# The start of a one-layer language-model tower: order of the first loads, a spare gather, x by parts, the convolution ahead of the third q/k chunk

**Profile.** The page is one execution under the profiler, slowest core; times in us unless marked ns, Lnnn a source line. Parts: engine busy times, 40 slices in busy tenths (PEclk is TensorE's granted clock), DMA queues, the critical chain, the costliest instruction groups (busy, mean ns, idle before and its releaser), DMA issues.

```text
span 91.7 us, 1314 instructions; the slowest of 8 cores (88.5 to 91.7 us)
## 1 busy us (share of the span) xinstructions
PE 80.3 (88%) x451; PEld 65.7 (72%) x452; DVE 62.3 (68%) x115; ACT 43.7 (48%) x94; POOL 50.2 (55%) x75
## 2 busy tenths in 40 slices
PE   5959932999999989999999997999999999998810
PEld 5927712788888758887799976979999877764500
DVE  0162459384559958988999449978468728789860
ACT  4024040854897938657264022224239558568400
POOL 5018739430799987887910340029980900767860
PEclk9999999589999999999999999999999999999998
DMA  0979626979899000000000000000000000030035
GB/s 19 249 202 308 206 75 195 304 247 298 227 297 155 3 0 0 4 0 7 7 0 0 0 0 0 0 0 0 7 0 0 0 0 0 0 114 0 0 135 208
DMA packets 4214, 7.49 MB, mean 82 GB/s; under 512 B 944, under 2 KB 1968, under 8 KB 4208
## 3 DMA queue, kind: packets, MB, share of 16 engines
q1 hardware_dynamic: 3792, 6.76, 26.5%
q0 software_dynamic: 128, 0.26, 1.2%
q10 hardware_dynamic: 288, 0.39, 1.2%
HBM read 6.36 MB, written 1.05 MB: 81 GB/s over the span
## 4 chain that ended last, share of the span: by engine, by line
PE 45%; POOL 15%; DVE 13%; issue 10%; DMA 7%; ACT 5%; DVEq 0%; SPq 0%; POOLq 0%; ACTq 0%
POOL wvo_lo L338 9%; PE acc L651 6%; PE acc L741 6%; PE tr L790 5%; DMA idx<-in_x_idx 5%; DVE ex L1149 4%; PE acc L712 3%; PE acc L764 3%; PE acc L864 3%; DMA xs<-in_emb,idx 3%; PE tok L790 3%; PE acc L817 3%; POOL xs L318 3%; PE acc L809 3%; PE acc L810 3%
## 5 line engine op out<-in xcount | busy, mean ns | idle before, releaser
L338 POOL TENSOR_TENSOR wvo_lo<-raw_vo,wvo_hi 128x512 fp32r<-128x512 f32 x6 | 8.9, 1527 | 4.4 <-ACT wvo_hi L451 4.4
L451 ACT ACTIVATE wqk_hi<-acc 128x512 fp32r<-128x512 f32 x8 | 4.8, 599 | 13.2 <-PE acc L764 6.7
L651 PE MATMUL acc<-zt_hi,qk_hi 128*128 128x256 f32 x32 | 9.2, 286 | 0.0
L651 PE MATMUL acc<-zt_lo,qk_hi 128*128 128x256 f32 x32 | 9.0, 281 | 0.0
L651 PE MATMUL acc<-zt_hi,qk_lo 128*128 128x256 f32 x32 | 9.0, 281 | 0.0
L451 ACT ACTIVATE wqk_hi<-raw_qk 128x1024 fp32r<-128x1024 f32 (+1 forms) x4 | 3.8, 948 | 8.3 <-DMA raw_qk<-in_wqk 8.3
L318 POOL DMA_INDIRECT xs<-in_emb,idx x4 | 4.7, 1176 | 5.1 <-DMA idx<-in_x_idx 4.2
L506 ACT ACTIVATE zt<-tok,bet,gam 128x128 f32<-128x128 f32 x16 | 6.0, 461 | 2.5 <-PE tok L753 2.5
L378 POOL TENSOR_SCALAR raw_qk<-raw_qk 128x512 f32<-128x512 f32 x4 | 2.9, 725 | 7.4 <-issue 7.4
L931 DVE TENSOR_TENSOR wqk_lo<-acc,wqk_hi 128x512 fp32r<-128x512 f32 x8 | 5.3, 671 | 1.8 <-ACT wqk_hi L451 1.8
L764 PE MATMUL acc<-vo_hi,zt_hi 128*128 128x512 f32 x16 | 6.4, 400 | 0.0
(11 more groups left out here) (187 smaller groups left out, 250.2 us busy)
## 6 DMA issues: line engine op xcount, KB each, us to landing
raw_vo<-in_wvo SPq DMA_DIRECT2D x4, 512.0 KB, 8.0
raw_qk<-in_wqk SPq DMA_DIRECT2D x3, 512.0 KB, 6.0
raw_qk<-in_ffn_w SPq DMA_DIRECT2D x1, 1024.0 KB, 8.3
out<-raw_vo SPq DMA_DIRECT2D x3, 256.0 KB, 2.1
raw_qk<-in_wqk SPq DMA_DIRECT2D x1, 256.0 KB, 4.4
raw_qk<-in_wqk ACTq DMA_DIRECT2D x1, 256.0 KB, 4.6
pos_sb<-in_pos SPq DMA_DIRECT2D x1, 256.0 KB, 8.1
fb_bc<-in_ffn_b SPq DMA_DIRECT2D x1, 256.0 KB, 9.2
```

The lines of the kernel that those rows point to most:

```text
L338: pool.tensor_tensor(wvo_lo[:, c, a, :], raw_vo[:, c, a, :], wvo_hi[:, c, a, :].bitcast(F32), ALU.subtract).then_inc(wvo_lo_ready, 1)
L451: return act.activation(dst, src, ACT.Copy, **kw)
L651: ins = pe.matmul(out_ap, l, r, start=(n == 0), stop=(n == len(terms) - 1))
```

**Old kernel.**

| what | value |
|---|---|
| time, median of 3 runs | 95.05 us (93.49 to 95.61) |
| time of the profiled execution | 93.53 us |
| its span on the slowest core | 91.7 us (cores 88.5 to 91.7) |
| busy share of the span, TensorE / VectorE / ScalarE / GpSimd | 88% / 68% / 48% / 55% |
| chain that ended last, shares | TensorE 45%, GpSimd 15%, VectorE 13%, issue 10%, DMA 7%, ScalarE 5% |
| granted TensorE clock, 40 slices of the span, in tenths | 9999999589999999999999999999999999999998 |
| mean DMA rate over the span | 82 GB/s |

**Reference program.**

```python
x = emb_table[sequences] * sqrt(128) + positional_encoding(512, 128)      # 512 tokens x 128
x = transpose(x)                                                         # 128 x 512
xc = causal_conv1d(x, conv_w, taps=3) + conv_b                           # 128 x 512
y0 = concat([x,  einsum('jt,jk->kt', softmax(x over channels), spos0)])
y1 = concat([xc, einsum('jt,jk->kt', softmax(xc over channels), spos1)])
h = concat([y0, y1])                                                     # 512 x 512 per sequence
h = h + attention(layernorm(h))      # its own layernorm, q, k, v, causal softmax, o_proj, residual
h = h + ffn(layernorm(h))            # int8-quantised activations and weights, 512 x 512, bias
```

**Modification.** It alters only the first third of the program. The indices are loaded ahead of the first half chunk of W_q. GpSimd gathers 16 rows into a buffer that nothing reads before it waits for the indices. The sync engine asks for the third q/k chunk (index 2) when GpSimd has passed its last gather; the fourth no longer waits for the last gather to land, and the position matrices are loaded after the third. x is scaled, has its positions added and is transposed in four parts, each as it lands. The high part of the convolution weights is made by ScalarE and the low part by GpSimd; the parts of the position matrices are made later. TensorE does the convolution ahead of the third chunk, and ScalarE copies x out of PSUM ahead of that chunk's high part. The exponentials of both token softmaxes are written to PSUM and not to SBUF.

```diff
--- before.py
+++ after.py
@@ -46,6 +46,7 @@
 WARM_UPS = 34
 QK_ORDER = (2, 3, 0, 1)
 HALF = 2 * P
+REHEARSED = 16
 
 
 def cols(i, n=1):
@@ -66,6 +67,8 @@
 
 
         idx = sb("idx", [P, NT], I32)
+        first_row = sb("first_row", [P, 1], I32)
+        spare = sb("spare", [P, E])
         pos_sb = sb("pos_sb", [P, NT, E])
         ident = sb("ident", [P, P])
         ident_bf = sb("ident_bf", [P, P], BF16)
@@ -146,6 +149,7 @@
         acc = [ctx.enter_context(nc.psum_tensor(f"acc{i}", [P, T], F32)) for i in range(4)]
         tok = [ctx.enter_context(nc.psum_tensor(f"tok{i}", [P, T], F32)) for i in range(2)]
         tr = [ctx.enter_context(nc.psum_tensor(f"tr{i}", [P, T], F32)) for i in range(2)]
+        exp_bank = (tr[0], tok[0])
         vo_bank = (tr[0], tr[1], acc[2], acc[3])
         z_bank = (tok[1], tok[0])
         s_bank = (tok[0], tok[1], tr[0], tr[1])
...
@@ -264,15 +275,15 @@
             def pair(dst, src, c, loaded):
                 sp.dma_start(dst[:, c, :, :], src[c * P:(c + 1) * P, :, :]).then_inc(loaded[c], 16)
 
+            sp.dma_start(idx[:, :], x_idx).then_inc(idx_loaded, 16)
             sp.dma_start(raw_qk[:, 0, 0, :], wqk[0:P, 0, :]).then_inc(q0_loaded, 16)
-            sp.dma_start(idx[:, :], x_idx).then_inc(idx_loaded, 16)
             pair(raw_qk, wqk, 1, qk_loaded)
             sp.dma_start(pos_sb[:, :, :], pos.rearrange("(j p) e -> p j e", p=P)).then_inc(pos_loaded, 16)
             sp.dma_start(conv_f[:, :, :], conv_w).then_inc(conv_loaded, 16)
             sp.dma_start(conv_bias[:, :], conv_b.rearrange("(p a) -> p a", a=1)).then_inc(conv_loaded, 16)
-            sp.dma_start(spos_f[:, :, :], spos).then_inc(conv_loaded, 16)
+            sp.wait_ge(gathers_asked, 1)
             pair(raw_qk, wqk, 2, qk_loaded)
-            sp.wait_ge(gathered[NT - 1], 16)
+            sp.dma_start(spos_f[:, :, :], spos).then_inc(spos_loaded, 16)
             pair(raw_qk, wqk, 3, qk_loaded)
             for c in range(NT):
                 pair(raw_vo, wvo, c, vo_loaded)
@@ -298,6 +309,7 @@
         @block.gpsimd
         def _(pool):
             def constants():
+                pool.memset(first_row[:, :], 0).then_inc(consts, 1)
                 pool.memset(ident[:, :], 0.0).then_inc(consts, 1)
                 pool.memset(mask_f[:, :], 0.0).then_inc(consts, 1)
                 pool.memset(round_c[:, :], ROUND).then_inc(consts, 1)
@@ -305,12 +317,18 @@
                 pool.memset(minus_half[:, :], -0.5).then_inc(consts, 1)
                 pool.memset(x_hi[:, 0:PAD].bitcast(F32), 0.0).then_inc(consts, 1)
                 pool.memset(x_lo[:, 0:PAD].bitcast(F32), 0.0).then_inc(consts, 1)
-                pool.wait_ge(consts, 7)
+                pool.wait_ge(consts, 8)
                 pool.affine_select(out=ident[:, :], in_=ident[:, :], compare_op=ALU.not_equal, fill=1.0,
                                    base=0, pattern=[[-1, P]], channel_multiplier=1).then_inc(consts, 1)
 
                 pool.affine_select(out=mask_f[:, :], in_=mask_f[:, :], compare_op=ALU.is_ge, fill=MASKED,
                                    base=0, pattern=[[-1, P]], channel_multiplier=1).then_inc(consts, 1)
+
+            def rehearse_gather():
+
+                pool.indirect_dma_start(
+                    spare[0:REHEARSED, :], None, emb,
+                    bass.IndirectOffsetOnAxis(ap=first_row[0:REHEARSED, :].bitcast(U32), axis=0)).then_inc(rehearsed, 16)
 
             def gather():
                 for j in range(NT):
@@ -318,6 +336,17 @@
                     pool.indirect_dma_start(
                         xs[:, j, :], None, emb,
                         bass.IndirectOffsetOnAxis(ap=idx[:, j:j + 1].bitcast(U32), axis=0)).then_inc(gathered[j], 16)
+
+            def tell_gathers_asked():
+
+                pool.sem_inc(gathers_asked, 1)
+
+            def conv_lo_part():
+
+                pool.wait_ge(xs_ready, NT)
+                pool.wait_ge(conv_hi_ready, 1)
+                pool.tensor_tensor(conv_lo[:, :, :], conv_f[:, :, :], conv_hi[:, :, :].bitcast(F32), ALU.subtract)\
+                    .then_inc(conv_lo_ready, 1)
 
             def wqk2_lo_part(a):
 
@@ -411,7 +440,10 @@
                 pool.tensor_tensor(f[:, i, :], f[:, i, :], h2b[:, i, :], ALU.add).then_inc(out_ready, 1)
 
             constants()
+            rehearse_gather()
             gather()
+            tell_gathers_asked()
+            conv_lo_part()
             wqk2_lo_part(1)
             wqk2_lo_part(0)
             tok_h()
@@ -459,10 +491,20 @@
                 act.wait_ge(q0_loaded, 16)
                 copy(wqk_hi[:, 0, 0, :], raw_qk[:, 0, 0, :]).then_inc(wqk_hi_ready, 1)
 
+            def conv_hi_part():
+
+                act.wait_ge(conv_loaded, 2 * 16)
+                copy(conv_hi[:, :, :], conv_f[:, :, :]).then_inc(conv_hi_ready, 1)
+
+            def spos_hi_part():
+
+                act.wait_ge(spos_loaded, 16)
+                copy(spos_hi[:, :, :], spos_f[:, :, :]).then_inc(spos_hi_ready, 1)
+
             def tok_exp_rows(n, src):
                 act.wait_ge(tok_max, n + 1)
                 for j in range(NT):
-                    ins = act.activation(ex[n][:, j, :], src[:, j, :], ACT.Exp, bias=nmx[:, n, j:j + 1],
+                    ins = act.activation(exp_bank[n][:, cols(j)], src[:, j, :], ACT.Exp, bias=nmx[:, n, j:j + 1],
                                          accum_out=esum[:, n, j:j + 1])
                 ins.then_inc(tok_exp, 1)
 
@@ -582,11 +624,12 @@
             act.dma_start(raw_qk[:, 0, 1, :], wqk[0:P, 1, :]).then_inc(qk_loaded[0], 16)
             wq0_hi()
             weight_hi(raw_qk, wqk_hi, 1, qk_loaded, wqk_hi_ready)
+            conv_hi_part()
+            tok_x()
             weight_hi(raw_qk, wqk_hi, 2, qk_loaded, wqk_hi_ready)
-            tok_x()
             tok_exp_rows(0, xs)
+            spos_hi_part()
             weight_hi(raw_qk, wqk_hi, 3, qk_loaded, wqk_hi_ready)
-            act.wait_ge(conv_loaded, 3 * 16)
             tok_conv()
             weight_hi(raw_vo, wvo_hi, 0, vo_loaded, wvo_hi_ready)
             tok_sel(0)
@@ -663,8 +706,8 @@
                     pe.matmul(s_bank[LATE[0]][:, :], q_t[:, 0, cols(LATE[0])], w_t[:, 0, :], start=True, stop=True)
 
             def tok_x():
-                pe.wait_ge(xs_ready, 1)
                 for j in range(NT):
+                    pe.wait_ge(xs_ready, j + 1)
                     ins = pe.transpose(tok[0][:, cols(j)], xs[:, j, :], ident[:, :])
                 ins.then_inc(x_ps, 1)
 
@@ -677,7 +720,7 @@
                 ins.then_inc(sel_ps, 1)
 
             def tok_conv():
-                pe.wait_ge(small_split, 6)
+                pe.wait_ge(conv_lo_ready, 1)
                 pe.wait_ge(x_lo_ready, 1)
                 split_product(tok[0][:, :], [((conv_hi[:, k, :], conv_lo[:, k, :]),
                                               (x_hi[:, k:k + T], x_lo[:, k:k + T])) for k in range(TAPS)])\
@@ -686,7 +729,9 @@
             def tok_ext(n):
                 pe.wait_ge(sel_lo_ready, n + 1)
                 if n:
-                    pe.wait_ge(tok_exp, 2)
+                    pe.wait_ge(tok_norm, 2)
+                else:
+                    pe.wait_ge(spos_lo_ready, 1)
                 split_product(tok[1 - n][:, :], [((spos_hi[:, n, :], spos_lo[:, n, :]),
                                                   (sel_hi[:, :], sel_lo[:, :]))]).then_inc(ext_ps, 1)
 
@@ -789,6 +834,8 @@
                     for t, (l, r) in enumerate(((qt_hi, zt_hi), (qt_hi, zt_lo), (qt_lo, zt_hi))):
                         pe.matmul(s_bank[i][:, 0:w], l[:, c, cols(i)], r[:, c, 0:w],
                                   start=(c == 0 and t == 0), stop=False)
+                if n == 0:
+                    pe.wait_ge(small_split, 2)
                 pe.matmul(s_bank[i][:, cols(i)], ident_bf[:, :], mask_bf[:, :], start=False, stop=True)\
                     .then_inc(s_ps, 1)
 
@@ -868,10 +915,10 @@
             warm_up()
             qk_terms(0, (0, 1, 2))
             qk_terms(1, (0, 1, 2))
-            pe.wait_ge(consts, 9)
+            pe.wait_ge(consts, 10)
             tok_x()
+            tok_conv()
             qk_terms(2, (0, 1))
-            tok_conv()
             tok_sel(0)
             qk_terms(2, (2,))
             tok_conv_t()
@@ -934,17 +981,13 @@
                 return x.unsqueeze(2).to_broadcast([P, NT, E])
 
             def constant_parts():
-                dve.wait_ge(consts, 9)
+                dve.wait_ge(consts, 10)
                 dve.tensor_copy(ident_bf[:, :], ident[:, :]).then_inc(small_split, 1)
                 dve.tensor_copy(mask_bf[:, :], mask_f[:, :]).then_inc(small_split, 1)
 
-            def small_parts():
-                dve.wait_ge(conv_loaded, 3 * 16)
-                dve.tensor_copy(conv_hi[:, :, :], conv_f[:, :, :]).then_inc(small_split, 1)
-                dve.tensor_copy(spos_hi[:, :, :], spos_f[:, :, :]).then_inc(small_split, 1)
-                dve.wait_ge(small_split, 4)
```

(27 more changed lines are left out.)

**Estimate beforehand.** Until about 34 us the kernel was taken to wait for x. Indices 0.45, spare gather 1.4 and pass by parts 1.3 plus 0.6 us gave 3.7 us, taken from 95.05 us to forecast 91.4 us, range 89.5 to 93.3.

**Outcome.** The kernel became slower. It takes 97.81 us (median of 4 runs, 97.51 to 98.28); the kernel before, run beside it, takes 95.22 us. The ratio is put at 1.04, with a 95% interval of 1.026 to 1.054 (the two medians alone give 1.03); it comes from the fast runs alone, and the medians, means and spans further down leave out runs and cores at a clock of about 0.83, which pairs of cores showed in some runs and, in the kernel with the wait removed, in every run (105.06 to 105.88 us), so that spans stand in place of its time. In the profiled execution (98.28 us) the slowest core spans 96.5 us, where it was 91.7 us.

The account below looks back on a forecast made before the run.

Parts of the forecast that it names:

- The indices first and the spare gather bring the gathers forward by about 1.9 us: Kernel start: indices first about 0.45 us; spare gather 1.4 us, from 0.86 us plus the half microsecond before the first gather.
- The third chunk of q/k weights is asked for at about 10.2 us: Weight loads during the gathers: third q/k chunk asked for at about 10.2 us, landing near 13.7 instead of 12.4.
- Every load behind it is asked for earlier: Loads behind the third q/k chunk: all asked for earlier than in the kernel before; no separate size given.
- x stands in PSUM 3.7 us earlier: From index load through transposes: 0.45 us indices, 1.4 spare gather, 1.3 plus 0.6 pass by parts; x 3.7 us earlier.
- The spare gather saves the 0.86 us by which the first gather is longer: First gather: its 0.86 us excess over the second and the half microsecond after the indices leave the path, 1.4 us.
- The strongest case on the other side: Third chunk and later weights wait for queues idle 9 to 12 us; gain under 1.5 us, 94 us; no separate chance.
- The convolution ahead of the third chunk has no cost in the sum: After the transposes: 3.18 us of matmuls move behind the convolution, still due before the last chunk; helps as third chunk comes later.
- A gain at the start reaches the end: From the v/o weight splits on GpSimd at 23.50 us nearly everything follows as one piece, so a gain there reaches the end.

**Why the prediction was wrong.**

The main cause of the loss: the changed kernel asks for about 3 MB of weights before the gathers of x (the loads of embedding rows that GpSimd issues) have landed, and the last gather's data then takes 7.92 us instead of 2.42 to arrive (slowest cores; on average 7.6 instead of 2.8). With only the old wait for the last gather put back, the changed kernel fell from 97.81 us (95.22 for the kernel before beside it) to 94.6 us (94.08 beside it). With only that wait removed from the kernel before, the gather's data took 7.94 us, and the span was 95.3 to 96.8 us (four cores) instead of 88.5 to 91.7.

The forecast was 91.4 us (89.5 to 93.3). Step by step:

- *The indices first and the spare gather bring the gathers forward by about 1.9 us: the number held, its parts did not.* On the average of the cores the last gather was issued at 8.80 us instead of 10.82. But 1.46 us of that is a first gather that starts earlier, where 0.95 was forecast (0.45 for the indices, a half behind them); on the slowest core the indices alone landed 1.1 us earlier. The other 0.56 us is the four gathers taking less time together, where 0.86 was forecast. That the two errors nearly cancel is luck. In the other five kernels with this part of the change the last gather went out at 9.28 to 9.52 us, 1.3 to 1.5 us earlier.
- *The third chunk of q/k weights is asked for at about 10.2 us, when the last gather has been issued, and lands near 13.7: this step failed.* It is where the forecast went wrong, as the fourth chunk and the v/o weights stand right behind it. The signal was a bare semaphore increment behind the four gathers in GpSimd's list. The forecast took it to go out in list order; the trace shows the request at 6.78, when the first gather had ended and the third and fourth had not begun. With the increment tied to a small memset behind the gathers, the request came at 11.21 and the time was 94.06 us, level with the kernel before (94.08): the loss is gone, but the forecast gain is not there either. The Trainium skill says in "Advanced Engine Details and Errata", section "Sequencer Loop", that engine instructions are pushed into a queue, that control instructions are executed by the sequencer's microcode, and that others can be queued meanwhile; the trace agrees, with an increment 3.2 us ahead of the last gather it stands behind.
- *Every load behind it is asked for earlier, counted as pure gain: wrong in sign.* The forecast had the removed wait for the last gather before it in the diff and priced only the time it gave back. Between 13 and 15 us the DMA engines now moved 314 GB/s instead of 45, and it was weights that nobody could use before x. "DMA: Bandwidth & Descriptors" of the Trainium skill, section "Queues, rings and completion order", says that each DMA engine takes turns between its queues by whole packets. The trace fits with taking turns and not with standing at the end of one line: the last gather, issued at 10.02, landed at 17.94, ahead of the v/o chunks, the first of which was asked for at 8.10. How the 5.5 us divide between turns, descriptor writing and memory was not measured.
- *x stands in PSUM 3.7 us earlier: mis-sized even with the gathers protected.* With the wait put back, ScalarE's copy of x began 1.5 us earlier on average. The last gather went out 1.5 us earlier but landed only 0.2 us earlier (13.43 against 13.63), so its data took 4.15 us instead of 2.81. With the third chunk asked for only behind the last gather it took 3.3 us, so a part of that is likely the third chunk in the queues. The forecast took the landing time of 2.42 us as fixed. What remained came from x by parts: the last part takes 0.30 us, the whole pass 1.70.
- *The spare gather saves the 0.86 us by which the first gather is longer, and half a microsecond between the indices and the first gather: mostly not.* On the slowest core the first became 1.14 us and the second 1.77, where they were 1.80 and 0.94. The four together took 4.80 us, before 4.70. From the landing of the indices to the first gather it was 0.97 us and is 0.85.
- *The strongest case on the other side was a starved TensorE with idle DMA queues, 94 us: right that TensorE would wait and drop its clock, wrong in the reason and the size.* The queues were not idle but moved weights at 314 GB/s.
- *The convolution ahead of the third chunk has no cost in the sum: wrong, and the second cause.* The forecast had it that eight matmuls of that chunk only change places. But they were what TensorE did between the transposes of x and the convolution, while ScalarE and VectorE copy and split x; without them it idles, its clock halves (granted 0.50 where it was 1.00), and the convolution takes 4.18 us instead of 2.12. In the kernel before TensorE stood idle for 3.3 us ahead of the transposes too, and its clock dropped, but those eight matmuls took the slow stretch, and the convolution behind them ran at full clock. With the wait put back the change still stood at 94.6 us (kernel before 94.08); with the old order of TensorE and ScalarE put back as well, and GpSimd no longer holding its part of the convolution weights back until x is there, it took 92.14 us (kernel before 93.8). So once the gathers were protected, the new order cost about 2.2 us, more than half of the 3.7 us that the forecast had expected from an early x. On the slowest cores most of it is the clock: with the wait alone back, the stretch from the copy of x to the first normalisation was 19.6 us on the two cores whose convolution ran at half clock and 17.2 us on the five at full clock, and the same stretch with the order back was 16.3 to 17.5 us. That is a comparison between cores of one execution; how much the low part of the position matrices, which now stands in VectorE's way, and the rest cost was not run apart.
- *The exponentials in PSUM had no term in the sum.* The multiplication that follows them took 0.69 us instead of 0.87; no run took this part alone.
- *A gain at the start reaches the end: held.* From the first normalisation to the end every core at full clock there, in all eight kernels, took 57.6 to 58.5 us, whatever came before.

Neither loss was the whole: with the old order alone and the loads as changed, the time was 96.38 us; with both put back, the rest of the change is worth about 1.4% (interval 0.2% to 2.6%) against the kernel before. The indices first, the spare gather and x by parts, alone on the kernel before, took 92.49 us (93.8 beside it), which is the same gain within the uncertainty.

**What to carry to other kernels.**

A wait between a small urgent transfer and a large one that comes later may look like lost time, and be what keeps the small one fast; before removing it, ask what will be in the queues when the small one is issued. A semaphore increment by itself tells that the sequencer came by, not that the instructions ahead of it in the list have run: tie the signal to an instruction that must come behind them, and look in the trace at when it went out. Work that sits before a wait is also what fills it: moving it behind can leave the engine idle and, on TensorE, cost the clock of what follows (here 4.18 us for a convolution of 2.12).

**What the runs showed of the hardware that had not been expected.**

A gather that begins on GpSimd while VectorE runs its 1.23 us float32 subtraction doesn't just become slower. In all eight kernels, leaving aside the first gather of a kernel without the spare one, 101 gathers began inside such a subtraction. Of these, 95 ended 0.80 to 0.83 us behind its end, at whatever point they had begun; four that began in its last 0.1 us and two that began within 0.04 us of its start took the usual 0.94 us. Gathers that began outside one took 0.94 to 1.23 us. The first gather without a spare one ended 1.15 to 1.17 us behind it in all 16 cases. So the spare gather took off an estimated 0.35 us, the difference of these distances, and the rest of the long first gather was VectorE's. "SBUF — State Buffer" of the Trainium skill, section "SBUF: two separate sides", tells of an exclusive lock on the port pair that VectorE shares with GpSimd, which a VectorE operation with two SBUF inputs takes against a GpSimd operation that reads SBUF, and which the one that starts first keeps for its whole instruction. The fixed distance behind the end fits a lock and not a shared rate. That the first to start holds up the other was seen one way only: the 88 subtractions that began while a gather was running took 1.22 to 1.23 us, as others do.
